# Statistics of two units at once on VectorE, hidden units formed by ScalarE and GpSimd alone

**Trace summary.** How to read it: one execution, slowest core, us unless ns; L and a number is a source line. 1 busy time by engine, 2 the same in 40 slices (tenths; PEclk the granted TensorE clock), 3 DMA queues, 4 the chain that set the end, 5 groups by cost and what they waited for, 6 DMA issues and landing times.

```text
span 2736.6 us, 77574 instructions
## 1 busy us (share of the span) xinstructions
PE 2628.9 (96%) x19825; PEld 2325.5 (85%) x19825; DVE 2611.6 (95%) x10652; ACT 2630.5 (96%) x18115; POOL 2546.3 (93%) x7024
## 2 busy tenths in 40 slices
PE   6889999999999999999999999999999999999888
PEld 4579999899988888888888888888888888888777
DVE  7879999999999999999999999999999999999988
ACT  6889999999999999999999999999999999999866
POOL 3599999999999999999999999999999999999832
PEclk9999999999999999999999999999999999999989
DMA  4400000000000000000000000000000000000012
GB/s 108 111 21 4 7 7 7 7 4 7 7 7 7 4 7 7 7 6 4 7 7 7 7 4 7 7 7 7 4 7 7 7 7 5 7 7 20 2 43 66
DMA packets 77838, 39.39 MB, mean 14 GB/s; under 512 B 28624, under 2 KB 77392, under 8 KB 77392
## 3 DMA queue, kind: packets, MB, share of 16 engines
q1 hardware_dynamic: 77392, 34.43, 4.7%
HBM read 23.93 MB, written 10.49 MB: 13 GB/s over the span
## 4 chain that ended last, share of the span: by engine, by line
PE 64%; ACT 31%; DVE 3%; issue 1%; POOL 0%; DMA 0%; SPq 0%; POOLq 0%; ACTq 0%
PE PS L947 49%; ACT JUNK L517 25%; PE PS L938 11%; PE PS L860 3%; ACT ARENA L503 3%; ACT ARENA L449 1%; ACT STD L509 1%; DVE ST L578 1%; DVE NM L593 1%; PE PS L984 1%; ACT ARENA L560 0%; DVE ARENA L629 0%; DVE MV L584 0%; DMA ARENA<-in_adj 0%; ACT ARENA L477 0%
## 5 line engine op out<-in xcount | busy, mean ns | idle before, releaser
L395 POOL TENSOR_SCALAR ARENA<-NA,PB 128x128 f32<-128x128 f32 x6912 | 2437.8, 374 | 0.0
L734 DVE SCALAR_TENSOR_TENSOR ARENA<-PS,W,ARENA 128x128 f32<-128x128 f32 x8064 | 2174.3, 331 | 0.4
L517 ACT ACTIVATE JUNK<-PS 128x128 bf16<-128x128 f32 x8192 | 2166.7, 397 | 4.5 <-PE PS L947 4.4
L517 ACT ACTIVATION_READ_ACCUMULATOR JUNK<-PS 128x1 f32 x8192 | 2091.1, 331 | 0.0
L947 PE MATMUL PS<-NW2C,ARENA 128*128 128x128 f32 x14848 | 2004.5, 276 | 0.0
L947 PEld LDWEIGHTS PS<-NW2C,ARENA 128*128 128x128 f32 x14848 | 1910.1, 192 | 89.6 <-issue 53.1
L938 PE MATMUL PS<-AROWS,SEL 128*128 128x512 bf16 x2048 | 780.1, 381 | 18.6 <-DVE ARENA L734 15.4
L503 ACT ACTIVATE ARENA<-NA,PB 128x128 f32<-128x128 f32 x768 | 392.3, 516 | 2.0 <-POOL ARENA L365 2.0
L947 PEld LDWEIGHTS PS<-W2C,ARENA 128*128 128x128 f32 x1536 | 258.7, 189 | 150.2 <-issue 135.7
L947 PE MATMUL PS<-W2C,ARENA 128*128 128x128 f32 x1536 | 322.3, 291 | 18.8 <-POOL ARENA L395 3.7
L938 PEld LDWEIGHTS PS<-AROWS,SEL 128*128 128x128 bf16 x2048 | 202.1, 99 | 55.9 <-DVE ARENA L734 32.8
(11 more groups left out here) (99 smaller groups left out, 814.2 us busy)
## 6 DMA issues: line engine op xcount, KB each, us to landing
ARENA<-in_adj SPq DMA_DIRECT2D x32, 256.0 KB, 3.9
a_scratch<-ARENA SPq DMA_DIRECT2D x16, 384.0 KB, 3.5
AROWS<-a_scratch SPq DMA_DIRECT2D x64, 96.0 KB, 2.1
X<-in_x SPq DMA_DIRECT2D x16, 256.0 KB, 4.0
ADJS<-in_adj SPq DMA_DIRECT2D x64, 64.0 KB, 1.8
out_x<-X SPq DMA_DIRECT2D x16, 256.0 KB, 2.4
W<-in_L_gnn_W SPq DMA_DIRECT2D x4, 64.0 KB, 2.9
B0R<-in_L_gnn_b SPq DMA_DIRECT2D x1, 64.0 KB, 4.3
```

The lines of the kernel that those rows point to most:

```text
L395: ins = nc.gpsimd.tensor_scalar(HID[:, slot(k), u, :], NA[:, g // GPG * P:g // GPG * P + P], PB[:, j:j + 1], -BIG, ALU.min, ALU.max)
L517: ins = nc.scalar.activation(JUNK[:, b % (BANKS // 2), u, :], PS[:, b, u * P:u * P + P], ACT.Square, accum_out=VAR[:, slot(k), i:i + 1])
L734: ins = nc.vector.scalar_tensor_tensor(out=part, in0=z, scalar=W[:, pslot(k), w:w + 1], in1=part, op0=ALU.mult, op1=ALU.add)
```

**Timings so far.**

- time, median of 3: 2756.62 us (2738.99 to 2758.67)
- the profiled execution: 2738.46 us, span 2736.6 us
- granted TensorE clock, mean: 0.991
- busy: PE, DVE, ACT, POOL: 2628.9, 2611.6, 2630.5, 2546.3 us

**Task.**

```python
hi = jnp.einsum('bsh,hk->bsk', x, W1[:H])
hj = jnp.einsum('bsh,hk->bsk', x, W1[H:])
h = jax.nn.relu(hi[:, :, None, :] + hj[:, None, :, :] + b1)
y = jnp.einsum('bijk,kl->bijl', h, W2) + b2
y = _layernorm(y, gamma, beta)
out = jnp.einsum('bij,bijh->bih', adj, y)
```

**Patch.** DVE forms no hidden units any more. Of the 16 units of a pair ACT now forms 2.5 on average (one of each of three groups, two of the fourth) and POOL 13.5. ACT squares 14 units of a pair: the sums of squares of units 0 and 1 of its first group come from one `bn_stats` on DVE, which reads both units from PSUM interleaved, so that what it gives for even elements is unit 0 and for odd ones unit 1. `VAR` has three words for a unit to hold that form. The statistics of the next pair are taken in the pair ahead, between the third last and the last sum of the group before; the reciprocal stands one sum later than before. ACT takes its squares in another order, and waits for `pair_stats` in between.

```diff
--- before.py
+++ after.py
@@ -53,8 +53,7 @@
 QUADS = P // QUAD
 PARTS = 3
 CYCLE = 4
-ON_ACT = ((0,), (0,), (0,), ())
-ON_DVE = ((), (1,), (), (0,))
+ON_ACT = ((0,), (0,), (0,), (0, 1))
 assert BODY % CYCLE == 0 and HEAD % CYCLE == 0
 PAIRS = GROUPS // 2
 BIG = 3.0e38
@@ -95,7 +94,7 @@
         MEANS = sb("MEANS", [P, 4])
         IDENT = sb("IDENT", [P, P])
         GAMR = sb("GAMR", [P, P])
-        RAMP = sb("RAMP", [P, P // (CYCLE * UG), 3]); SENT = sb("SENT", [P, 1])
+        RAMP = sb("RAMP", [P, GPG + P // (CYCLE * UG)]); SENT = sb("SENT", [P, 1])
         DIAGE = sb("DIAGE", [P, P])
         MRAW = sb("MRAW", [GRAPHS, P], U8); MROW = sb("MROW", [GRAPHS, P])
         SEL = sb("SEL", [P, QUADS], BF16)
@@ -128,7 +127,7 @@
         UP = share(RINGS + SLOTS * CW, GRING * PARTIALS * P).rearrange("p (h u l) -> p h u l", h=GRING, u=PARTIALS)
         AROWS = sb("AROWS", [P, GRING, QUAD * P], BF16)
         ADJS = sb("ADJS", [P, GRING, P])
-        VAR = sb("VAR", [P, RING, UG]); STD = sb("STD", [P, 2, 2 * UG])
+        VAR = sb("VAR", [P, RING * UG, 3]); STD = sb("STD", [P, 2, 2 * UG])
         RSTD = sb("RSTD", [P, 2, 2 * UG]); W = sb("W", [P, 2, 2 * UG])
 
         PS = ctx.enter_context(nc.psum_tensor("PS", [P, 8, 512], F32))
@@ -173,13 +172,8 @@
         def on_act(k):
             return ON_ACT[(HEAD + k) % CYCLE]
 
-        def on_dve(k):
-            return ON_DVE[(HEAD + k) % CYCLE]
-
-        def formed(table, it, k):
-            per = [len(u) for u in table]
-            done, r = divmod(HEAD + k + 1, CYCLE)
-            return it * (BODY // CYCLE * sum(per)) + (done * sum(per) + sum(per[:r]))
+        def formed(g):
+            return sum(len(ON_ACT[i % CYCLE]) for i in range(g + 1))
 
         def gslot(k):
             return (HEAD + k) // GPG % GRING
@@ -225,7 +219,7 @@
 
         rows_in = [sem(f"rows_in{b}") for b in range(GRING)]
         staged = [sem(f"staged{b}") for b in range(GRING)]
-        hid_ready = sem("hid_ready"); pool_hid = sem("pool_hid"); act_hid = sem("act_hid"); z_ready = sem("z_ready")
+        pair_stats = sem("pair_stats"); pool_hid = sem("pool_hid"); act_hid = sem("act_hid"); z_ready = sem("z_ready")
         squared = sem("squared"); std_ready = sem("std_ready"); rstd_ready = sem("rstd_ready")
         weight_ready = sem("weight_ready"); summed = sem("summed"); u_kept = sem("u_kept")
 
@@ -341,9 +335,11 @@
             nc.gpsimd.memset(EPSC[:], EPS).then_inc(pool_const, 1)
             nc.gpsimd.memset(RAMP[:], 1.0).then_inc(const_step, 1)
             pool.wait_ge(const_step, 3)
-            nc.gpsimd.affine_select(out=RAMP[:], in_=RAMP[:], compare_op=ALU.not_equal, fill=0.0, base=0,
-                                    pattern=[[-CYCLE * UG, P // (CYCLE * UG)], [-UG, 3]],
-                                    channel_multiplier=1).then_inc(pool_const, 1)
+            nc.gpsimd.affine_select(out=RAMP[:, 0:GPG], in_=RAMP[:, 0:GPG], compare_op=ALU.not_equal, fill=0.0, base=0,
+                                    pattern=[[-UG, GPG]], channel_multiplier=1).then_inc(pool_const, 1)
+            nc.gpsimd.affine_select(out=RAMP[:, GPG:], in_=RAMP[:, GPG:], compare_op=ALU.not_equal, fill=0.0,
+                                    base=-((CYCLE - 1) * UG + 1),
+                                    pattern=[[-CYCLE * UG, P // (CYCLE * UG)]], channel_multiplier=1).then_inc(pool_const, 1)
             nc.gpsimd.affine_select(out=IDENT[:], in_=IDENT[:], compare_op=ALU.not_equal, fill=1.0, base=0,
                                     pattern=[[-1, P]], channel_multiplier=1).then_inc(ident_ready, 1)
             for t in range(PARTS):
@@ -390,7 +386,7 @@
             def pool_hidden(g, k):
                 if first_unit(k) == 0:
                     pool.wait_ge(b_kept, SLOTS + g // (GPG * NB) + 1)
-                for u in range(len(on_act(k)) + len(on_dve(k)), UG):
+                for u in range(len(on_act(k)), UG):
                     j = g * UG + u
                     ins = nc.gpsimd.tensor_scalar(HID[:, slot(k), u, :], NA[:, g // GPG * P:g // GPG * P + P],
                                                   PB[:, j:j + 1], -BIG, ALU.min, ALU.max)
@@ -450,7 +446,7 @@
                                                bias=nm[c][:, b:b + 1], scale=rs[c][:, b:b + 1])
                 ins.then_inc(L.h, 1)
 
-            act.wait_ge(pool_const, 4)
+            act.wait_ge(pool_const, 5)
 
 
             def keep_adjt(n, c, k):
@@ -494,11 +490,11 @@
             act.wait_ge(a_prod, CHUNKS)
             act.wait_ge(ab_ready, CHUNKS)
 
-            def act_hidden(g, k):
+            def act_hidden(g, k, units):
                 if first_unit(k) == 0:
                     act.wait_ge(b_kept, SLOTS + g // (GPG * NB) + 1)
                     act.wait_ge(na_kept, g // (GPG * NB) + 1)
-                for u in on_act(k):
+                for u in units:
                     j = g * UG + u
                     nc.scalar.activation(HID[:, slot(k), u, :], NA[:, g // GPG * P:g // GPG * P + P], ACT.Relu,
                                          bias=PB[:, j:j + 1], scale=-1.0).then_inc(act_hid, 1)
@@ -506,34 +502,37 @@
             def deviation(m, k):
                 s = slot(k)
                 act.wait_ge(squared, 4 * m + 4)
-                nc.scalar.activation(STD[:, pslot(k)], VAR[:, s:s + 2, :].rearrange("p g u -> p (g u)"), ACT.Sqrt,
+                nc.scalar.activation(STD[:, pslot(k)], VAR[:, s * UG:(s + 2) * UG, 2], ACT.Sqrt,
                                      bias=EPSC[:, 0:1], scale=1.0 / P).then_inc(std_ready, 1)
 
-            def squares(g, k, q):
+            def squares(g, k, q, units):
                 act.wait_ge(z_ready, 2 * g + (q + 1))
                 b = bank_at(k, q)
-                for u in range(QUAD):
+                for u in units:
                     i = q * QUAD + u
                     ins = nc.scalar.activation(JUNK[:, b % (BANKS // 2), u, :], PS[:, b, u * P:u * P + P],
-                                               ACT.Square, accum_out=VAR[:, slot(k), i:i + 1])
+                                               ACT.Square, accum_out=VAR[:, slot(k) * UG + i, 2:3])
                 ins.then_inc(squared, 1)
 
             def act_pair(it, k):
                 more = k + RING < BODY or not isinstance(it, int) or it < ITERS - 1
-                for e in range(2):
-                    for q in range(2):
-                        squares(group_at(it, k + e), k + e, q)
+                squares(group_at(it, k), k, 1, range(QUAD))
+                squares(group_at(it, k + 1), k + 1, 0, range(QUAD))
+                act.wait_ge(pair_stats, group_at(it, k) // 2 + 1)
+                squares(group_at(it, k), k, 0, range(2, QUAD))
+                squares(group_at(it, k + 1), k + 1, 1, range(QUAD))
                 if more:
-                    act_hidden(group_at(it, k + RING), k + RING)
+                    act_hidden(group_at(it, k + RING), k + RING, on_act(k + RING)[:1])
                 deviation(it * (BODY // 2) + (HEAD + k) // 2, k)
                 if more:
-                    act_hidden(group_at(it, k + RING + 1), k + RING + 1)
+                    act_hidden(group_at(it, k + RING), k + RING, on_act(k + RING)[1:])
+                    act_hidden(group_at(it, k + RING + 1), k + RING + 1, on_act(k + RING + 1))
 
             for g in range(SLOTS):
-                act_hidden(g, g - HEAD)
+                act_hidden(g, g - HEAD, on_act(g - HEAD))
             act.wait_ge(a_part2, CHUNKS)
             for g in range(SLOTS, RING):
-                act_hidden(g, g - HEAD)
+                act_hidden(g, g - HEAD, on_act(g - HEAD))
             for k in range(-HEAD, 0, 2):
                 act_pair(0, k)
             for it in range(0, ITERS - 1):
@@ -657,8 +656,8 @@
                 dve.wait_ge(second_in, 16 * SECOND_LOADS)
                 nc.vector.tensor_reduce(MEANS[:, 0:1], W2[:], AX.X, ALU.add)
                 nc.vector.tensor_reduce(MEANS[:, 1:2], B2R[:], AX.X, ALU.add)
-                dve.wait_ge(pool_const, 4)
-                nc.vector.tensor_reduce(SENT[:], RAMP[:].rearrange("p a b -> p (a b)"), AX.X, ALU.min).then_inc(setup_step, 1)
+                dve.wait_ge(pool_const, 5)
+                nc.vector.tensor_reduce(SENT[:], RAMP[:], AX.X, ALU.min).then_inc(setup_step, 1)
                 dve.wait_ge(setup_step, 1)
                 nc.vector.tensor_scalar(MEANS[:, 2:4], MEANS[:, 0:2], 1.0 / P, None, ALU.mult).then_inc(setup_step, 1)
                 dve.wait_ge(setup_step, 2)
@@ -701,12 +700,10 @@
             all_steps(dve, step1)
 
 
-            def hidden(g, k):
-                dve.wait_ge(na_kept, g // (GPG * NB) + 1)
-                for u in on_dve(k):
-                    j = g * UG + u
-                    nc.vector.tensor_tensor(HID[:, slot(k), u, :], PB[:, j:j + 1].broadcast_to([P, P]),
-                                            NA[:, g // GPG * P:g // GPG * P + P], ALU.min).then_inc(hid_ready, 1)
+            def unit_pair_stats(g, k):
```

(23 more changed lines are left out.)

**After the run.** Run time went up by 0.61%.

The changed kernel takes 2774.21 us (median of 5, 2773.15 to 2776.55), the kernel before 2758.29 us beside it (median of 5; one run at 2738.99, four at 2756.62 to 2762.05). The ratio is 1.0061, with a 95% interval of 1.0042 to 1.0081: slower by 0.6%. The two profiled executions lie further apart, 2736.6 and 2774.8 us of span, since the profiled one of before is among the faster ones, near 2738 us.

The account below looks back on a forecast made before the run. POOL was taken to bound the kernel before at 4.75 us a pair, DVE the changed one at 4.80 us; 512 x 0.05 us = 26 us on 2756.6 us gives 2782 us, said as 2778 us, between 2738 and 2812 us.

Parts of the forecast that it names:

- POOL sets the pace before, and its load does not change: Loop of the kernel before: POOL has no idle time, 13.5 units of 0.3515 us make 4.745 us a pair, and keeps them.
- slack on ACT: ACT loses two squares (0.26 us each), gains one Relu of at most 0.46 us; the slack is worth nothing by itself.
- DVE takes over at 4.80 us a pair: Loop of the changed kernel: DVE's work becomes 4.80 us a pair, the longest of the four engines, against 4.75 us before.
- 4.605 - 0.19 + 0.39 = 4.80 us: DVE's work a pair: 4.605 us before, less 0.19 us for its unit, plus 0.39 us for statistics over 256 PSUM elements.
- the 4.605 us: DVE's own work a pair in the kernel before: two pairs' 9.50 us less a 0.29 us wait, divided by 2.
- the one marked: DVE's single wait for ACT's root in the two pairs read from the kernel before, 0.29 us.
- The later reciprocal takes the waits for the root away: DVE's loop in the changed kernel: no more waits for ACT's root, already assumed in the 4.80 us sum.
- The unit on DVE holds POOL up: Way to a faster kernel: DVE's unit, reading SBUF twice, slows POOL; without it POOL needs 4.55 us at 0.337 us each.
- the 27 units in 9 us: POOL's units formed while DVE stood idle in the kernel before: 0.333 us each against 0.3515 us.
- The faster outcome: POOL at 4.55 us, statistics costing DVE only 0.27 us: DVE's 4.68 us gives 2721 us; faster by over 1%, chance 0.12.

**Why the prediction was right in its time, and which of its steps missed.**

**What sets the time of the changed kernel.** DVE does. The loop takes 4.833 us a pair, and DVE is busy for 200.00 of 200 us in its middle. 4.65 us of that is DVE's own work, among it 0.338 us for the new statistics; the other 0.18 us is a wait inside the product for the weights, which reads SBUF with both inputs while POOL reads it too. Two runs show DVE's part: with the statistics left out the changed kernel took 2679.6 us, and with POOL's instructions over half of the columns, DVE's work unchanged, 2683.8 us; the kernel before stood at 2738.6 us beside them. (The first leaves two sums of squares out, the second half of POOL's work, so neither is a kernel to use.) With the product behind the last sum and the statistics behind the product, the same work in another order, the loop was 4.774 us and the time 2759.5 us, where the changed kernel took 2781.3 us. Between the profiled executions of the kernel before and the changed one the loop grew by 0.075 us a pair, 511 times, which is the 38 us between their spans of 2736.6 and 2774.8 us.

The wait decides the sign. Without it DVE would need 4.65 us a pair and POOL 4.645 us, both under the 4.758 us of the kernel before; 511 x 0.11 us, some 55 us less than before, is an estimate of what the change would then be worth. No run has all of the work without the wait.

**"POOL sets the pace before, and its load does not change": half right.** POOL was never idle, with a loop of 4.758 us. But the prediction held slack on ACT to be worth nothing, and ACT stood at 4.75 us itself: with DVE's unit left out of the kernel before, POOL was relieved, and the time went from 2738.6 to only 2731.2 us, since ACT then ran without a gap. Moving two squares off ACT was needed for any gain beyond these 7 us: once they were off, and the statistics left out as well, the loop was 4.645 us, bound by POOL.

**"DVE takes over at 4.80 us a pair": the right engine, nearly the right size, by two errors that offset each other.** The step that missed is that DVE's own work is all that DVE needs. The own work was put at 4.605 - 0.19 + 0.39 = 4.80 us; measured where POOL doesn't hold the product it is 4.65 us. The statistics over 256 elements cost 0.34 us, not 0.39 us. And the 4.605 us, read from two pairs, held waits beside the one marked: about 0.05 us a pair in the product, and about 0.06 us a pair ahead of the reciprocal, where the distances between starts show 0.37 and 0.04 us of waiting and the marks 0.29 us. Missing from the sum was the product's wait for POOL: the product, 16 columns wide, costs DVE 0.261 us from its start to the next instruction on average, 0.152 us in the kernel before, and 0.075 us where POOL doesn't hold it. The change moved it behind the statistics, to where it starts 0.03 us into a POOL instruction of 0.37 us in most pairs and ends with it. 4.65 + 0.19 = 4.84 us is within 0.01 us of the measured loop. That 4.80 us came so near to it is luck: the own work was put 0.15 us too high, and the wait of 0.19 us was left out.

**The later reciprocal takes the waits for the root away: right.** DVE's rows in the loop show no wait for ACT any more.

**"The unit on DVE holds POOL up", the way to a faster kernel: right as a mechanism, and not enough to turn the sign.** The POOL instruction that started behind the unit took 0.46 us to the next start instead of 0.34 us, once a pair. The size was put too high: the 27 units in 9 us were counted with a part of one at each end, and from start to start POOL took 0.341 us there too, not 0.333 us. With DVE's unit gone, and nothing else in its way, POOL ran at 4.645 us a pair (the run without statistics), not 4.55 us. The faster outcome needed DVE below that as well, and the measured 4.83 us is above it.

**The size against the measured medians.** 2778 us was forecast and 2774.2 us measured, 0.6% above the kernel before: within 1%, which was given a chance of 0.47. Part of the agreement is luck with the base. The sum started from the median of 2756.6 us and added 26 us for 0.05 us a pair; the loop of 4.75 us, though, was read from an execution of 2738 us. From that one the changed kernel is 38 us away, not 26 us, and in a second set of runs it was 1.5% (1.26 to 1.66%) above the kernel before, which stood at 2738.7 us there; measured so, it is slower by over 1%, which was given 0.41. Why the kernel before runs now near 2738 us and now near 2758 us isn't known: both its profiles are of the faster runs.

**What to carry to other kernels.**

When work moves between engines that all stand near the same pace, list the floor of every engine from the starts of its instructions, and not only the one that shows no idle time; then add the waits that an instruction hides in its own length, since they aren't listed as idle time (0.19 us of 4.84 us here, with DVE busy for 200.00 of 200 us). A DVE instruction with two inputs in SBUF can cost nearly as much as the POOL instruction that it meets, though it has only 16 columns (0.31 against 0.34 us here); look at its length beside that of the same instruction where POOL is idle. If a profile's own time is not that of the median, take the sum and the base from the same execution.

**What the runs showed of the hardware that was not expected.**

- The product of 128 x 16 elements took 0.15 us with POOL done and 0.39 us when it started 0.03 us after a POOL instruction. The wait is part of its length; DVE's rows show no idle time.
- The wait goes both ways: a POOL instruction that started 0.02 us after a DVE instruction with two inputs in SBUF took 0.48 us instead of 0.36 us. Even a product that started 0.14 us after a POOL instruction could go first: it took 0.15 us and the POOL instruction 0.44 us instead of 0.37 us. Sums with one input in SBUF and one in PSUM kept 0.258 us from start to start beside POOL.
- One `bn_stats` over two interleaved units in PSUM, 128 x 256 elements, costs DVE 0.338 us from its start to the next instruction, where a sum over 128 x 128 elements costs 0.258 us.
- POOL over 64 columns instead of 128 came down only from 0.343 to 0.282 us from start to start.
- ACT's root started 0.03 us after the running sum of the last square had ended. In the kernel before without DVE's unit this made the Relu ahead of the root cost 0.40 us, where the others cost 0.29 us.
